# A fused Perceiver kernel: one lane of context loaded in setup, keys projected before queries, retention in one block, expert rows scattered to their tokens

### What is the reference?

```python
# 1 slot attention, 3 rounds: softmax over the slots, then a GRU
Pn = rmsnorm(ctx, w)
attn = softmax(einsum(q, Pn @ Wk.T) * SCALE, axis=slots); updates = attn @ (Pn @ Wv.T)
# 2 linear attention with exp features
# 3 mixture of 8 experts, one for each token, 256 tokens an expert at most
dispatch = zeros((E, CAPACITY, H)).at[top1, slot].add(tokens * keep[:, None])
expert_out = gelu(dispatch @ wi) @ wo
out = residual + weight[:, None] * expert_out[top1, slot]
# 4 masked attention over ctx, 16 heads of 8
scores = where(mask == 0, -1e9, (x @ Wq.T) @ (ctx @ Wk.T).T) / sqrt(8)
out = softmax(scores) @ (ctx @ Wv.T) @ Wo.T + bo
# 5 retention, 8 heads: rotary q and k, a decay, rmsnorm of each head, a gate
o = rms((q @ k.T * decay) @ v) * g_norm_w; out = (o * silu(x @ Wg)) @ Wo
# 6 mixture of 8 experts, two for each token, and a shared one
```

### What does the change do?

Setup loads the turned context of one lane and the rows of one of its batches; the norm block behind it and slot attention's SyncE program issue the rest of the four lanes. In the capacity mixture each slot row carries one more element, the number of its token (or of a spare row). Each expert's rows are scattered by it to a DRAM buffer in token order, which is read back in four parts. In masked attention the query block is gone: key pieces are projected first, in four banks, queries follow, and they are split and stacked in two parts (the first 8 batches, then 24). The 128 fills that made the head mask `blk2` are replaced by two reductions of the identity on VectorE, and the fills left stand in the attention block. Retention's five blocks are one. Its projections for rotation, values and gates alternate in eight banks, and turning and output projection follow each quarter. The core of the diff:

```diff
-                for l in range(4):
-                    sp.wait_ge(keys.zeroed, l + 1)
-                    keys.load_turned(sp, l, l)
-                    keys.load_rows(sp, l, l)
+                sp.wait_ge(keys.zeroed, 4)
+                keys.load_turned(sp, 0, 0)
+                keys.load_rows(sp, 0, 0, (0,))
...
+    def load_rows(self, sp, p, l, batches=(0, 1)):
...
+                keys.load_rows(sp, 1, 1)
+                for l in (2, 3):
+                    keys.load_turned(sp, l, l)
+                    keys.load_rows(sp, l, l)
...
-        TK, DS, DT = m.sb("tokens", [128, T, D]), m.sb("dispatched", [128, T, D]), m.sb("dispatchedT", [128, T * 128])
+        TKI, DSI, DT = m.sb("tokens", [128, T, D + 1]), m.sb("dispatched", [128, T, D + 1]), m.sb("dispatchedT", [128, T * 128])
+        TK, DS = TKI[:, :, 0:D], DSI[:, :, 0:D]
...
+        slots_dram = nc.dram_tensor("slots_in", (TRASH + 128 * T, D + 1), fp32, kind="Internal").ap()
+        home_dram = nc.dram_tensor("tokens_out", (128 * T + TRASH, D), fp32, kind="Internal").ap()
...
-            sp.dma_start(slots_dram[0:TRASH, :].rearrange("(t p) d -> p t d", p=128), TK[:, :, :]).then_inc(zeroed, 16)
-            sp.dma_start(eout_dram[TRASH:TRASH + 128, :], zrow[:, :]).then_inc(zeroed, 16)
+            sp.dma_start(slots_dram[0:TRASH, :].rearrange("(t p) d -> p t d", p=128), TKI[:, :, :]).then_inc(zeroed, 16)
+            sp.dma_start(home_dram[0:128 * T, :].rearrange("(t p) d -> p t d", p=128), TK[:, :, :]).then_inc(zeroed, 16)
...
+        nc.gpsimd.iota(TKI[:, :, D], pattern=[[128, T]], base=128 * T, channel_multiplier=1, allow_small_or_imprecise_dtypes=True).then_inc(zero, 1)
...
-                sp.dma_start(DS[:, :, :], slots_dram[0:TRASH, :].rearrange("(t p) d -> p t d", p=128)).then_inc(back, 16)
-                for e in range(X8):
-                    sp.wait_ge(eo, e + 1)
-                    rows = eout_dram[CAP * e:CAP * e + CAP, :].rearrange("(t p) d -> p t d", p=128)
-                    sp.dma_start(rows, DS[:, SL * e:SL * e + SL, :]).then_inc(eo_out, 16)
-                sp.wait_ge(eo_out, 16 * X8)
-                sp.wait_ge(zeroed, 32)
+                sp.dma_start(DSI[:, :, :], slots_dram[0:TRASH, :].rearrange("(t p) d -> p t d", p=128)).then_inc(back, 16)
+                sp.wait_ge(returned, 16 * T)
+                for n in range(4):
+                    sp.dma_start(TK[:, 4 * n:4 * n + 4, :], home_dram[512 * n:512 * n + 512, :].rearrange("(t p) d -> p t d", p=128)).then_inc(got[n], 16)
...
+                nc.gpsimd.iota(TKI[:, :, D], pattern=[[128, T]], base=0, channel_multiplier=1, allow_small_or_imprecise_dtypes=True).then_inc(const, 1)
+                pool.wait_ge(const, 3)
                 pool.wait_ge(routed, 1)
-                pool.wait_ge(zeroed, 32)
                 pool.wait_ge(s.normed_act, 4)
                 for t in range(T):
                     nc.gpsimd.indirect_dma_start(out=slots_dram, out_offset=bass.IndirectOffsetOnAxis(ap=idx[:, t:t + 1], axis=0),
-                                                 in_=TK[:, t, :], in_offset=None).then_inc(sent, 16)
-                pool.wait_ge(eo_out, 16 * X8)
+                                                 in_=TKI[:, t, :], in_offset=None).then_inc(sent, 16)
                 pool.wait_ge(sent, 16 * T)
-                for t in range(T):
-                    nc.gpsimd.indirect_dma_start(out=TK[:, t, :], out_offset=None, in_=eout_dram,
-                                                 in_offset=bass.IndirectOffsetOnAxis(ap=gidx[:, t:t + 1], axis=0)).then_inc(got, 16)
-                pool.wait_ge(got, 16 * T)
+                pool.wait_ge(homed, 1)
+                for e in range(X8):
+                    pool.wait_ge(eo, e + 1)
+                    for k in range(SL * e, SL * e + SL):
+                        nc.gpsimd.indirect_dma_start(out=home_dram, out_offset=bass.IndirectOffsetOnAxis(ap=home[:, k:k + 1], axis=0),
+                                                     in_=DS[:, k, :], in_offset=None).then_inc(returned, 16)
+                pool.wait_ge(returned, 16 * T)
...
+                nc.vector.tensor_copy(home[:, :], DSI[:, :, D]).then_inc(homed, 1)
...
-                dve.wait_ge(got, 16 * T)
                 for t in range(T):
+                    if t % 4 == 0:
+                        dve.wait_ge(got[t // 4], 16)
...
+        AHEAD = slice(0, 512), slice(512, B * S)
+        K_FIRST = (PB, MB, S2[2], OB)
+        CONSTS = 7
+
+        def k_bank(b, n):
+
+            return K_FIRST[n] if b == 0 else PB
...
+                def stack_queries(k):
+
+                    for t, part in sorted(enumerate(PARTS_Q), key=lambda x: x[1]):
+                        sp.wait_ge(q_split, 3 * k + part + 1)
+                        for a in range(2):
+                            sp.dma_start(QR[t:ROWS:len(PARTS_Q), 4 * a:4 * a + 4, AHEAD[k]], Qparts[64 * a:64 * a + 64, part, AHEAD[k]]).then_inc(q_stacked[k], 16)
+
+                stack_queries(0)
                 stack(0, 0, 0)
                 stack(0, 0, 1)
+                stack_queries(1)
+                sp.wait_ge(q_stacked[1], 192)
...
+                    pool.wait_ge(q_stacked[0 if b < 8 else 1], 192)
...
+                for h in range(2):
+                    nc.gpsimd.affine_select(out=eye2[:, :], in_=eye2[:, :], compare_op=ALU.not_equal, fill=1.0, base=-64 * h,
+                                            pattern=[[-1, S]], channel_multiplier=1).then_inc(const, 1)
+                    pool.wait_ge(const, 2 + h)
...
+                parts(0)
                 prepare(0, 0)
-                parts(0)
-
-                pool.wait_ge(split, 1)
+                parts(1)
+                prepare(1, 1)
+                pool.wait_ge(q_stacked[1], 192)
+                pool.wait_ge(q_ready, 2)
                 nc.gpsimd.memset(ones_rows(KF[1]), ONES).then_inc(ones_set, 1)
                 pool.wait_ge(ones_set, 1)
-                for b in range(1, B):
+                for b in range(2, B):
...
-                for n in range(8):
+                pe.wait_ge(w_loaded, 80)
+                for n in range(4):
                     project(0, n)
+                for q in range(4):
+                    nc.tensor.matmul((S1 + S2)[q][:, :], wq[:, :], c.XNT[:, 512 * q:512 * q + 512], start=True, stop=True).then_inc(q_mm, 1)
+                for n in range(4, 8):
+                    project(0, n)
+                pe.wait_ge(q_out, 4)
+                pe.wait_ge(bank_zero, 2)
+                pe.wait_ge(const, CONSTS)
...
+                for k, cols in enumerate(AHEAD):
+                    dve.wait_ge(q_high, k + 1)
+                    nc.vector.tensor_tensor(QT[:, cols], QT[:, cols], Qparts[:, 0, cols], ALU.subtract).then_inc(q_rest, 1)
+                    dve.wait_ge(q_rest, k + 1)
+                    nc.vector.tensor_copy(Qparts[:, 1, cols], QT[:, cols]).then_inc(q_split, 2)
+                    dve.wait_ge(q_split, 3 * k + 2)
+                    nc.vector.tensor_tensor(Qparts[:, 2, cols], QT[:, cols], Qparts[:, 1, cols], ALU.subtract).then_inc(q_split, 1)
+                    if k == 0:
+                        nc.vector.memset(OB[:, :], 0.0)
+                        nc.vector.memset(mw[:, :, :], 0.0)
+                        for x in range(2):
+                            last = nc.vector.memset(V[x][:, :, :, F:F + 1], 1.0)
+                        last.then_inc(bank_zero, 1)
+                link(nc.vector.tensor_reduce(out=acc[:, 0:16], in_=c.ident[:, :].rearrange("p (n r) -> p n r", r=DH), op=ALU.add, axis=AX.X))
+                nc.vector.tensor_reduce(out=blk2[:, :], in_=acc[:, 0:16].rearrange("p (h x) -> p x h", x=2), op=ALU.add, axis=AX.X).then_inc(bank_zero, 1)
+                dve.wait_ge(bank_zero, 2)
+                nc.vector.memset(ones_rows(KF[0]), ONES).then_inc(ones_low, 1)
...
+                for q in range(4):
+                    act.wait_ge(q_mm, q + 1)
+                    nc.scalar.activation(QT[:, 512 * q:512 * q + 512], (S1 + S2)[q][:, :], ACT.Copy, scale=float(DH) ** -0.5).then_inc(q_out, 1)
+                    if q in (0, 3):
+                        act.wait_ge(q_out, q + 1)
+                        nc.scalar.activation(Qparts[:, 0, AHEAD[q // 3]], QT[:, AHEAD[q // 3]], ACT.Copy).then_inc(q_high, 1)
...
+                pe.wait_ge(loaded, 16 * (len(loads) + 1))
+                for q in range(4):
+                    rotate(q)
+                    values_gates(2 * q)
+                    values_gates(2 * q + 1)
+                pe.wait_ge(roped, 8)
+                pe.wait_ge(blocked, 8)
+                score(0)
+                pe.wait_ge(v_out, 8)
+                pe.wait_ge(g_out, 8)
+                for r in range(1, 4):
+                    score(r)
+                for n in range(T // 2):
+                    weigh(n)
+                pe.wait_ge(half_set, 1)
+                for q in range(4):
+                    turn(q)
+                    if q > 0:
+                        project(q - 1)
```

(154 more changed lines are left out.)

106 lines of the change are left out of this document (42 added, 64 removed).

### Where does the old version spend its time?

The page is one execution under the profiler, slowest core; times in us unless marked ns, Lnnn a source line. Parts: engine busy times, 40 slices in busy tenths (PEclk is TensorE's granted clock), DMA queues, the critical chain, the costliest instruction groups (busy, mean ns, idle before and its releaser), DMA issues. The chain is left out here.

```text
span 2303.7 us, 52683 instructions
## 1 busy us (share of the span) xinstructions
PE 1972.4 (86%) x21353; PEld 1522.4 (66%) x21576; DVE 1413.6 (61%) x4247; ACT 1013.7 (44%) x1956; POOL 922.9 (40%) x668
## 2 busy tenths in 40 slices
PE   0899898998965333899999999999999999777998
PEld 0798898998964231466666666666666666575665
DVE  1678878778765222666666666666666665644444
ACT  0334434344331111466666666666666666312221
POOL 0667768677641336333443334433344331030000
PEclk9999999998986665799999999999999999857999
DMA  8006115051003124556655556544665441002000
GB/s 258 1 1 202 29 59 172 2 186 45 1 2 93 43 56 109 132 125 144 144 118 120 124 144 144 121 119 123 144 144 121 120 107 44 18 2 62 1 1 19
DMA packets 118802, 207.33 MB, mean 90 GB/s; under 512 B 12672, under 2 KB 77216, under 8 KB 118560
## 3 DMA queue, kind: packets, MB, share of 16 engines
q1 hardware_dynamic: 117536, 201.86, 34.1%
q0 software_dynamic: 1024, 2.10, 0.4%
HBM read 117.82 MB, written 4.26 MB: 53 GB/s over the span
## 5 line engine op out<-in xcount | busy, mean ns | idle before, releaser
L1206 DVE CUSTOM_DVE_ANT_0 ma_masked_scores<-ma_scores,ma_mask_bias 128x512 bf16<-128x512 f32 (+1 forms) x1024 | 558.6, 573 | 344.4 <-PE ma_scores L1127 341.4
L1274 ACT ACTIVATE ma_eT<-ma_scoresT 128x512 f32<-128x512 f32 (+1 forms) x832 | 481.0, 596 | 168.9 <-PE ma_scoresT L1146 147.1
L1146 PEld LDWEIGHTS ma_scoresT<-ma_q_blocks,ma_k_stack 99*128 99x128 bf16 (+1 forms) x3328 | 259.0, 99 | 177.2 <-issue 20.7
L1127 PE MATMUL ma_scores<-ma_k_stack,ma_q_blocks 96*128 96x512 bf16 (+1 forms) x1024 | 338.6, 342 | 11.1 <-DMA ma_k_stack<-ma_k_parts 3.7
L1146 PE MATMUL ma_scoresT<-ma_q_blocks,ma_k_stack 99*128 99x128 bf16 (+1 forms) x3328 | 322.4, 218 | 13.1 <-issue 0.7
L546 PE MATMUL sa_scores<-sa_qT,sk_ctxT 128*128 128x64 f32 x2496 | 295.0, 280 | 1.1 <-ACT sa_qT L393 1.1
L546 PEld LDWEIGHTS sa_scores<-sa_qT,sk_ctxT 128*128 128x128 f32 x2496 | 293.1, 198 | 1.9 <-ACT sa_qT L393 1.9
L1073 POOL CAST ma_k_parts<-ma_k_rest 128x1601 bf16<-128x1601 f32 x32 | 48.6, 1518 | 553.3 <-DVE ma_k_rest L1196 553.3
L1144 PE MATMUL ma_scoresT<-ma_eyes,ma_mask_bias 128*128 128x512 bf16 (+1 forms) x609 | 231.2, 380 | 0.0
L1157 PE MATMUL ma_sums<-ma_eT,ma_v 128*17 128x128 f32 x6656 | 219.4, 274 | 0.0
L1082 POOL TENSOR_SCALAR ma_mask_bias<-ma_mask_raw 128x1601 bf16<-128x1601 int32 x32 | 180.3, 5634 | 63.5 <-PE ma_scoresT L1146 63.1
(11 more groups left out here) (282 smaller groups left out, 3031.5 us busy)
## 6 DMA issues: line engine op xcount, KB each, us to landing
ma_k_stack<-ma_k_parts SPq DMA_DIRECT2D x384, 200.1 KB, 4.3
sk_ctxT<-in_ctxT SPq DMA_DIRECT2D x32, 800.5 KB, 6.9
ma_ctxT<-in_ctxT SPq DMA_DIRECT2D x32, 800.5 KB, 6.9
ma_mask_raw<-in_mask SPq DMA_DIRECT2D x64, 400.2 KB, 6.5
sk_pn<-in_ctx SPq DMA_DIRECT2D x32, 768.0 KB
ma_q_stack<-ma_k_stack SPq DMA_DIRECT2D x12, 256.0 KB
tm_w<-in_ew SPq DMA_DIRECT2D x24, 128.0 KB
cm_wi<-in_wi SPq DMA_DIRECT2D x1, 2048.0 KB, 10.3
```

What stands on the lines that cost most here:

```text
L1127: nc.tensor.matmul(S1[r % 2][:, 0:w], Q[k][0:ROWS, 4 * a + j, :], KS[k][0:ROWS, 4 * a + j, o:o + w], start=True, stop=True).then_inc(score ...
L1146: last = nc.tensor.matmul(out[0:h, 128 * j:128 * j + 128], KS[kb][0:ROWS + 3, 4 * av + j, 128 * ch:128 * ch + h], Q[kb][0:ROWS + 3, 4 * av ...
L1206: nc.vector.tensor_tensor_reduce(out=masked[r % 2][:, 0:w], in0=S1[r % 2][:, 0:w], in1=mb[k][:, o:o + w], scale=1.0, scalar=-3e38, op0=ALU ...
L1274: nc.scalar.activation(ET[g % NE][0:h, :], S2[g % 3][0:h, :], ACT.Exp).then_inc(exped, 1)
```

### How fast was the old version?

| | |
|---|---|
| time, median of 3 | 2309.05 us (2308.87 to 2309.17) |
| profiled execution | 2305.45 us, span 2303.7 us |
| TensorE busy | 1972.4 us (86%) |
| VectorE busy | 1413.6 us (61%) |
| ScalarE, GpSimd busy | 1013.7 us (44%), 922.9 us (40%) |

### What happened to the run time?

The edit saved 4.2% of the run time.

The changed kernel takes 2213.71 us (median of 4 executions, 2199.62 to 2223.66) against 2309.09 us (2308.87 to 2309.17): a ratio of 0.958 (95% interval 0.953 to 0.964), so 95 us less. The profiled execution took 2223.66 us, with a span of 2221.9 us; it is the longest of the four.

The account below looks back on a forecast made before the run. The prediction took stages run one after another on one core as the bound, so savings at four joints come off the end: 32 + 14 + 27 + 21 = 94 us, 2309 - 94 = 2215, with stalls 2218 us, range 2203 to 2240.

Parts of the forecast that it names:

- Setup, 32 us forecast: Setup's end: with one lane of context left for SyncE to issue, it ends near 16 us, not 47.7 us: 32 us less.
- Capacity mixture, 14 us: Capacity experts' tail: rows sent home as each expert ends bring the end from 853.9 to near 837.5 us: 14 us less.
- Masked attention, 27 us: Masked attention's head: keys first, nearly all fills gone, first masked score at 892 to 894 us, not 920.8: 27 us less.
- Retention, 21 us: Retention: about 9 us less before the weighing, and about 8 us instead of 20 after the last power: 21 us in all.
- The way to the other side: Masked attention: TensorE's clock staying low 300 us longer returns 138 us; with 50 us of context waits, near 2400 us; slower 0.02.

### Why was the prediction right?

Predicted were 2218 us, 2203 to 2240 us; measured were 2213.7 us. The main cause of the result is that waits at the joints between stages went, while the steady stretches kept their length: slot attention took 633.5 us before and 634.4 us after, masked attention behind its first masked score 1043.4 and 1044.3 us, the last mixture with the store 220.9 and 221.2 us. The four parts, each put alone into the kernel before, took 33.4, 16.6, 29.4 and 20.4 us off a 2307.4 us kernel, 99.8 us in sum, against 95 us for the whole.

- **Setup, 32 us forecast.** It was said that the stage lasts as long as SyncE issues four lanes of context, that one lane ends it near 16 us, and that the others arrive in time. The norm block behind setup starts at 16.7 us instead of 48.7 us. The third lane's rows were used at 48.8 us where 49 us had been forecast, with no wait. They had a larger margin than forecast: issued at 33.3 us, not near 42 us, since the second lane's rows cost 4.4 us of issue (28.0 to 32.4 us) and not the 9.9 us of a whole lane. With setup's part alone the kernel took 2273.9 us, 33.4 us less.
- **Capacity mixture, 14 us.** The tail was to shrink to two scatters, a landing and a read in four parts. From the end of the last expert's copy to the next stage it shrank from 29.0 to 12.4 us, 16.6 us less. The head grew by 2.4 us, where 2 us had been allowed for a second 1 MB of zeroing and rows one element longer. That this fits is luck, for little of the growth comes from there. VectorE waited for the zeroing until 703.84 us, 0.4 us longer than GpSimd, which started its block at 703.44 us. From the first scatter to the first expert's matmul, where the longer rows are moved, it took 33.3 us instead of 34.1 us. What grew most were the 32 matmuls of the logits, from 4.8 us at a granted clock of 0.76 to 7.0 us at 0.50. The net was 14.2 us in the profiled execution, and 16.6 us in the median with this part alone. The lines of GpSimd's and VectorE's start, in the changed kernel's timeline:

```profile
703.44 0.14 POOL L744 IOTA cm_trash_row<- 128x16 f32 x1 [5.08 <-POOLq L68]
...
703.84 1.65 DVE L91 BATCH_NORM_STATS2 cm_bn<-c_XN 128x6 f32<-128x128 f32 x8 [2.40 <-DMA tokens_out<-cm_tokens]
```

- **Masked attention, 27 us.** A chain of small GpSimd fills was to go (64 of them, 26.2 us in the trace of before) and keys were to be projected first, with VectorE's fill of the ones rows (constant rows of the stacked keys) as the new limit. The first masked score came 25.0 us and, in a second trace, 27.8 us earlier in its stage; the part alone gave 29.4 us. How much of it the missing fills gave and how much the new order was not measured apart. The first masked score did start as that fill ended, at 852.4 us, but TensorE's first score was ready at 851.6 us, only 0.8 us before. When GpSimd was made to let VectorE split the queries first, TensorE's first score came 2.8 us earlier and the first masked score stayed at the end of the fill, yet the stage became 2.6 us shorter. So the named limit holds for the first masked score and not for the stage, whose next key parts wait for the stacking of keys by DMA.
- **Retention, 21 us.** Of it 12 us were expected behind the start of the weighing and 9 us ahead of it. Behind it the stage became 11.1 us shorter in the first trace and 9.7 us in the second. Ahead of it the gain was 3.5 us in the first, with the first projections at half clock (1.91 us each), and 8.6 us in the second, with 1.02 us. Together these are 14.6 and 18.3 us; the part alone gave 20.4 us in the median. So the head is as forecast where the clock rises as early as it did before, and 5 us short where it doesn't, and the tail is 1 to 2 us short.
- **The way to the other side**, 138 us given back by a clock that stays low in masked attention, did not happen: its 32 batches kept their length to 1 us.

That the sum of 94 us meets the medians' 95 us so closely is luck in part. In the two traces the four parts gave 85.9 and 90.1 us, and the other stretches, linear attention above all, took 4.1 and 2.0 us of it back, which leaves 81.8 and 88.1 us. The rest up to 95 us lies in executions without a trace. The mechanism was right in all four places; the last 7 to 13 us of agreement are not accounted for by stage.

Not explained is the spread of the changed kernel, 2199.6 to 2223.7 us where the kernel before spread by 0.3 us beside it. On another occasion the kernel before spread by 5.9 us itself. Two traces of the changed kernel differ by 6.3 us. Of this, 2.8 us lie ahead of the first masked score, 0.9 us behind it, 5.1 us ahead of the weighing and 0.7 us in slot attention, against 1.1 us more each in setup and in the capacity mixture and 1.4 us more behind the weighing in the faster one. What its fastest executions gained beyond that was not traced.

### What carries over to other kernels?

Where stages run one after another, read what each joint waits for: here the last issue of a loader, a chain of tiny fills, a whole round trip by DRAM and idle engines at block ends cost 95 us of 2309 us, and no steady loop had to be touched. A gain at a joint can be summed from the profile's durations, as long as the next consumer's time of need is compared with the delayed loads. When a new limit is named, ask whether the stage's end hangs on it or only its first step does: here a step 0.3 us later went with a stage 2.6 us shorter. At each head and tail allow some microseconds either way for TensorE's clock (5.1 us at one of them here), and do not size a change by one profiled execution alone.

### What did the runs show of the hardware?

- VectorE instructions of 0.4 to 1.8 us took 3.0 to 5.6 us while GpSimd ran beside them, and the slow ones moved with GpSimd's instructions when those were delayed. The Trainium skill states, in "SBUF — State Buffer" under "SBUF: two separate sides", that the two engines share a pair of ports that one holds for its whole instruction while the other blocks, where VectorE runs in a two-port mode or has two SBUF inputs (the latter only against a GpSimd instruction that reads SBUF). The traces agree in the main: the cast took 0.43 us with GpSimd waiting and 3.05 us beside its subtraction of 3.34 us, and ended 0.3 us after it. But the subtraction of 4.50 us ended at 881.5 us, 1.0 us before the GpSimd instruction beside it, so a block over that whole instruction isn't what this row shows (GpSimd's spans are rough in the profile).
- TensorE's granted clock in the same code, after the same 16 transposes, rose 10 us into retention's norm block in one execution and about 18 us into it in another of the same kernel. With what it then granted in the scores (0.61 and 0.52) the start of the weighing moved by 5.1 us.
- The clock moves code that nobody changed: the 32 matmuls of the capacity mixture's logits took 4.8 us at a granted clock of 0.76 and 7.0 us at 0.50.
